# Queries and keys of three attentions: projected densely and split once, then spread by products with zero-one matrices

### What does this kernel compute?

```python
# ffn, "rope" in the kernel: all keys, rotary positions
q = (src @ Wq).reshape(Bb, Tt, H, DH).transpose(0, 2, 1, 3)
k = (src @ Wk_c @ Wk).reshape(Bb, Tt, H, DH).transpose(0, 2, 1, 3)
v = (src @ Wv_c @ Wv).reshape(Bb, Tt, H, DH).transpose(0, 2, 1, 3)
q = _apply_rope(q, sin, cos)
k = _apply_rope(k, sin, cos)
attn = jnp.einsum('bhqd,bhkd->bhqk', q, k) / np.sqrt(DH).astype(np.float32)
attn = jax.nn.softmax(attn, axis=-1)
sa = jnp.einsum('bhqk,bhkd->bhqd', attn, v)
...
# attn_b, "causal"
q = (x @ Wq.T).reshape(B, S, H, hd).transpose(0, 2, 1, 3)
k = (x @ Wk.T).reshape(B, S, H, hd).transpose(0, 2, 1, 3)
...
scores = jnp.where(mask, scores, jnp.finfo(scores.dtype).min)
p = jax.nn.softmax(scores, axis=-1)
...
# L1 attn_a, "band": 16 keys to either side, with biases, and one token that sees all
Q = (hidden_states[:, 1:] @ wq.T + bq).reshape(b, sq, H, D)
K = (hidden_states @ wk.T + bk).reshape(b, s, H, D)
...
scores = jnp.where(valid[None, None, :, :], scores, -1e+30)
attn = jax.nn.softmax(scores, axis=-1)
```

### What does the change do?

The padded weights and `spread` are gone from the ffn, causal and band attentions (the window attention keeps its own way). Queries and keys are made densely by one fp32 product each (128 rows for all 16 heads). ACT rounds each to fp32r (high part) and DVE subtracts that from the whole (low part), once for an attention; the parts lie in `ks`. For each group two fp32r products with 32-row slices of a zero-one matrix `pick` add the high and low parts in the 32-row blocks. ACT copies the queries from PSUM to `qs`, and the key blocks from PSUM straight to `km`; DVE copies two blocks of group 0. Group 3's keys wait in `ks` and are copied to `km` by ACT and POOL after group 0's pairs are scored. The order of the projections is keys first in causal and band. In the ffn the first dense product is that of the compressed keys and values. The nine zero products that stood between the first four projections and the first score are moved ahead of the projections in the ffn, and dropped in the others. Waits for `split_ready` become waits for the copies that empty the same bank. Not shown are renamed semaphores of the norm, memory sizes and signal counts.

```diff
-    spread = np.zeros((P, G, P))
-    for g in range(G):
-        for j in range(J):
-            for d in range(HD):
-                for part in range(PARTS):
-                    spread[(J * g + j) * HD + d, g, 32 * j + HD * part + d] = 1.0
-    c["spread"] = spread.reshape(P, -1)
+    pick = np.zeros((2, 2, P, P))
+    for row in range(P):
+        at = 32 * (row // HD % J) + row % HD
+        for key, lowest in enumerate((2, 1)):
+            for part in range(PARTS):
+                pick[key, int(part == lowest), row, at + HD * part] = 1.0
+    c["pick"] = pick.transpose(2, 0, 1, 3).reshape(P, -1)
...
-    a["cb_wq"], a["cb_wk"] = pad_cols(n("L0_attn_b_Wq").T), pad_cols(n("L0_attn_b_Wk").T)
+    a["cb_wq"], a["cb_wk"] = n("L0_attn_b_Wq").T, n("L0_attn_b_Wk").T
...
-    a["lo_wq"], a["lo_wk"], a["lo_wv"] = pad_cols(w[:P].T), pad_cols(w[P:2 * P].T), w[2 * P:].T
-    a["lo_bqk"], a["lo_bv"] = bias_cols(b[:P], b[P:2 * P]), b[2 * P:].reshape(1, P)
+    a["lo_wq"], a["lo_wk"], a["lo_wv"] = w[:P].T, w[P:2 * P].T, w[2 * P:].T
+    a["lo_bqk"], a["lo_bv"] = b[:2 * P].reshape(2, P).T, b[2 * P:].reshape(1, P)
...
+        parts_of = lambda key, low: ks[:, 2 * key + low, :]
...
+        def order_of(kind):
+
+            pair = (0, 1) if kind == "rope" else (1, 0)
+            return [(g, key) for g in range(G) for key in pair]
+
+        def keys_ready(g, j):
+
+            if g == 0:
+                return ("km_act", j + 1) if j < 2 else ("km_beside", j - 1)
+            if g < G - 1:
+                return "km_act", 2 + J * (g - 1) + j + 1
+            return ("km_act", 2 + J * (G - 2) + j + 1) if j < 2 else ("km_beside", 2 + j - 1)
+
+        def taken(g, key):
+
+            if not key:
+                return ("queries_ready", g + 1),
+            if g == G - 1:
+                return ("keys_kept", 1),
+            return (keys_ready(g, 1), keys_ready(g, J - 1)) if g == 0 else (keys_ready(g, J - 1),)
...
+            def spread_parts(kind, order, i, bank):
+
+                g, key = order[i]
+                seen = [k for _, k in order[:2]].index(key) + 1
+                rows = rows_of(g)
+                if i >= 6 and kind != "band":
+                    for name, n in taken(*order[i - 6]):
+                        pe.wait_ge(*due(name, n))
+                pe.wait_ge(*due("high_ready", seen))
+                mm(bank, pick[rows, key, 0, :], parts_of(key, 0)[rows, :], stop=False)
+                pe.wait_ge(*due("low_ready", seen))
+                mm(bank, pick[rows, key, 1, :], parts_of(key, 1)[rows, :], start=False).then_inc(sig["proj_ready"], 1)
...
+                order = order_of(kind)
                 if kind == "rope":
 
+                    mm(six[2][0:64, :], w["ff_wc"], h).then_inc(sig["rope_in"], 1)
                     mm(six[0], w["ff_wq"], h).then_inc(sig["rope_in"], 1)
                     mm(six[1], w["ff_wqs"], h).then_inc(sig["rope_in"], 1)
-                    mm(six[2][0:64, :], w["ff_wc"], h).then_inc(sig["rope_in"], 1)
                     pe.wait_ge(*due("kvc_done", 1))
                     mm(six[4], w["ff_wk"], kvc[0:32, :]).then_inc(sig["rope_in"], 1)
                     mm(six[5], w["ff_wks"], kvc[0:32, :]).then_inc(sig["rope_in"], 1)
+                    fill(FILL_KEYS, six[3])
+                else:
+                    mm(six[0], w[pre + "_wk"], h).then_inc(sig["rope_in"], 1)
+                    mm(six[1], w[pre + "_wq"], h).then_inc(sig["rope_in"], 1)
 
                 def project(i):
-                    g, key = i // 2, i % 2
-                    bank = banks[:, PROJECTION_BANKS[i], :]
-                    if i >= 6:
-                        pe.wait_ge(*due("split_ready", i - 5))
-                    cols = slice(g * P, (g + 1) * P)
-                    if kind == "rope":
-                        pe.wait_ge(*due("rope_done", key + 1))
-                        lhsT, rhs = late["spread"][:, cols], (rk if key else rq)
-                    else:
-                        lhsT, rhs = w[pre + ("_wk" if key else "_wq")][:, cols], h
-                    mm(bank, lhsT, rhs).then_inc(sig["proj_ready"], 1)
+                    spread_parts(kind, order, i, banks[:, PROJECTION_BANKS[i], :])
 
                 def project_values():
-                    pe.wait_ge(*due("split_ready", 3))
+                    for name, n in taken(*order[2]):
+                        pe.wait_ge(*due(name, n))
                     for t in range(NT):
                         o = banks[:, VALUES_BANK, t * P:(t + 1) * P]
                         tile = slice(t * P, (t + 1) * P)
@@ -747,9 +780,10 @@
 
                 def score_for_max(i):
                     g, qt, j = i // (NT * J), i % (NT * J) // J, i % J
-                    if i % (NT * J) == 0:
-                        pe.wait_ge(*due("km_act", 2 * (g + 1)))
-                        pe.wait_ge(*due("km_pool", 2 * (g + 1)))
+                    if i % GROUP == 0:
+                        pe.wait_ge(*due("queries_ready", g + 1))
+                    if qt == 0:
+                        pe.wait_ge(*due(*keys_ready(g, j)))
...
+                    if g == 0:
+                        for name, n in taken(*order[PROJECTION_BANKS.index(7)]):
+                            pe.wait_ge(*due(name, n))
...
-                fill(FILL_KEYS, six[1])
                 for u in range(UNITS + GROUP + LAG):
 
                     first = G * steps if u < GROUP + LAG else pairs_at(kind, u)[0] if pairs_at(kind, u) else first
                     held = first >= steps and first % steps in (1, 2, 3) and u >= GROUP + LAG
                     n = v["warm"][0 if u < GROUP + LAG else 1]
                     if u == 1:
-                        pe.wait_ge(*due("split_ready", 4))
+                        for name, n in taken(*order[3]):
+                            pe.wait_ge(*due(name, n))
                     if n and not held and u >= 1:
...
             def attend_band():
 
+                order = order_of("band")
+                mm(banks[:, 0, :], w["lo_wk"], h).then_inc(sig["rope_in"], 1)
+                mm(banks[:, 1, :], w["lo_wq"], h).then_inc(sig["rope_in"], 1)
+
                 def project(i):
-                    g, key = i // 2, i % 2
                     if i >= 4:
-                        pe.wait_ge(*due("split_ready", i - 3))
-                    lhsT = w["lo_wk" if key else "lo_wq"][:, g * P:(g + 1) * P]
-                    mm(banks[:, 4 + i % 4, :], lhsT, h).then_inc(sig["proj_ready"], 1)
+                        for name, n in taken(*order[i - 4]):
+                            pe.wait_ge(*due(name, n))
+                    spread_parts("band", order, i, banks[:, 4 + i % 4, :])
 
                 def project_values():
-                    pe.wait_ge(*due("split_ready", 5))
+                    for name, n in taken(*order[4]):
+                        pe.wait_ge(*due(name, n))
                     for t in range(NT):
                         o = banks[:, 4, t * P:(t + 1) * P]
                         mm(o, h[:, t * P:(t + 1) * P], w["lo_wv"], stop=False)
@@ -1040,13 +1081,15 @@
                 def scores(n):
                     g, qt = n // NT, n % NT
                     if qt == 0:
-                        pe.wait_ge(*due("km_act", 2 * (g + 1)))
-                        pe.wait_ge(*due("km_pool", 2 * (g + 1)))
+                        pe.wait_ge(*due("queries_ready", g + 1))
                     if n >= 2:
                         pe.wait_ge(*due("max_done", n - 1))
                     a, e = band_range(qt)
                     z = qt * (P + 2 * WIN)
                     for jp in range(2):
+                        if qt == 0:
+                            for j in (2 * jp, 2 * jp + 1):
+                                pe.wait_ge(*due(*keys_ready(g, j)))
                         o = banks[:, 2 * (n % 2) + jp, 0:2 * (e - a)]
                         mm(o, qs[:, g, qt * P:(qt + 1) * P], km[:, g % 3, 2 * jp:2 * jp + 2, a:e], stop=False)
                         m = mm(o, ident_b[:, :], bc(mask_b["band_qk"][:, z:z + e - a], 1, 2), start=False)
@@ -1054,6 +1097,9 @@
 
                 def maxima_to_rows(g):
                     pe.wait_ge(*due("mst_ready", g + 1))
+                    if g == 0:
+                        for name, n in taken(*order[7]):
+                            pe.wait_ge(*due(name, n))
                     if g >= 2:
                         pe.wait_ge(*due("cn_ready", g - 1))
                     for t in range(NT):
@@ -1143,7 +1189,6 @@
 
                 for i in range(4):
                     project(i)
-                fill(FILL_KEYS, six[1])
...
+            def first_keys(kind, bank):
+
+                i = order_of(kind).index((0, 1))
+                dve.wait_ge(*due("proj_ready", i + 1))
+                for j in range(2, J):
+                    r = rows_of(j)
+                    dve.tensor_scalar(km[r, 0, j, :], bank(i)[r, :], late["split_cols"][r, 2:3], None, ALU.add)\
+                        .then_inc(sig["km_beside"], 1)
+
```

(161 more changed lines are left out.)

18 lines of the change are left out of this document (8 added, 10 removed).

### Where does the old version spend its time?

One profiled execution on the slowest core, in us unless ns is written; L12 is line 12 of the kernel. 1 busy time (PEld: TensorE's weight loads), 2 busy tenths in 40 slices (PEclk: granted clock), 3 DMA queues, 4 the chain that ended last, 5 costly groups with the idle time before them and its releaser, 6 DMA issues.

```text
span 851.9 us, 10656 instructions; the slowest of 8 cores (840.9 to 851.9 us)
## 1 busy us (share of the span) xinstructions
PE 745.1 (87%) x4193; PEld 380.4 (45%) x4193; DVE 425.8 (50%) x851; ACT 326.9 (38%) x493; POOL 101.5 (12%) x126
## 2 busy tenths in 40 slices
PE   6566869999797999889997889999999898889998
PEld 2454343444333555344444346653444455534443
DVE  2773254985263665278825535434422378534322
ACT  3655312466321455254663035424022365341121
POOL 1258701000000100010000011010000431000000
PEclk9665887999898999999998989979999988799999
DMA  3001880000000000000000020000000000000000
GB/s 67 1 3 46 227 264 0 1 1 1 0 1 0 1 1 1 1 1 1 0 1 1 0 100 1 1 1 0 1 0 0 1 1 1 1 2 0 1 0 13
DMA packets 10070, 15.81 MB, mean 19 GB/s; under 512 B 3970, under 2 KB 6788, under 8 KB 9508
## 3 DMA queue, kind: packets, MB, share of 16 engines
q1 hardware_dynamic: 10020, 15.13, 6.0%
HBM read 14.86 MB, written 0.26 MB: 18 GB/s over the span
## 4 chain that ended last, share of the span: by engine, by line
PE 69%; DVE 14%; issue 7%; ACT 6%; POOL 3%; POOLq 1%; DMA 0%; ACTq 0%; SPq 0%; DVEq 0%; PEldq 0%
PE banks L665 63%; DVE work L1628 5%; POOL delta L2526 2%; ACT L2078 2%; ACT work L2078 2%; ACT delta L2078 1%; PE banks L809 1%; PE banks L700 1%; DVE hT L1506 1%; ACT sq L2078 1%; POOL kept L2475 1%; PE banks L769 1%; POOLq L624 1%; PE banks L815 1%; PE banks L685 0%
## 5 line engine op out<-in xcount | busy, mean ns | idle before, releaser
L2078 ACT ACTIVATE work<-banks 128x512 f32<-128x512 f32 (+8 forms) x261 | 173.2, 682 | 278.4 <-PE banks L665 271.6
L665 PE MATMUL banks<-work,weights 128*128 128x512 f32 (+1 forms) x432 | 211.4, 618 | 7.3 <-DVE work L1838 2.3
L665 PEld LDWEIGHTS banks<-work,weights 128*128 128x128 f32 (+1 forms) x432 | 80.8, 197 | 104.8 <-issue 87.5
L1628 DVE TENSOR_REDUCE work<-banks 128x1 f32<-128x512 f32 (+3 forms) x192 | 113.2, 620 | 28.6 <-PE banks L665 27.5
L665 PE MATMUL banks<-km,qs 128*128 128x512 f32 (+5 forms) x224 | 95.1, 451 | 7.8 <-DVE work L1628 2.7
L1896 DVE TENSOR_TENSOR work<-work,banks 128x512 f32<-128x512 f32 x64 | 44.0, 688 | 100.5 <-ACT work L2078 76.9
L665 PE MATMUL banks<-hT,weights 128*128 128x512 f32 x156 | 81.7, 633 | 2.3 <-ACT work L2078 1.2
L665 PE MATMUL banks<-qa,km 128*128 128x512 f32 (+5 forms) x256 | 71.9, 374 | 0.4
L665 PE MATMUL banks<-delta 32*32 32x32 f32 (+6 forms) x1124 | 45.6, 269 | 25.8 <-ACT delta L2078 8.7
L665 PEld LDWEIGHTS banks<-km,qs 128*128 128x128 f32 x224 | 41.7, 191 | 51.9 <-DVE work L1628 34.8
L665 PE MATMUL banks<-work,kept 128*32 128x512 f32 (+6 forms) x640 | 60.1, 445 | 0.9 <-ACT work L2078 0.8
(11 more groups left out here) (277 smaller groups left out, 777.7 us busy)
## 6 DMA issues: line engine op xcount, KB each, us to landing
weights<-in_mo_gate SPq DMA_DIRECT2D x1, 2048.0 KB
weights<-in_mo_up SPq DMA_DIRECT2D x1, 2048.0 KB
weights<-in_mo_down SPq DMA_DIRECT2D x1, 2048.0 KB, 9.0
weights<-in_ff_w SPq DMA_DIRECT2D x1, 1024.0 KB
delta<-in_band_qk SPq DMA_DIRECT2D x1, 320.0 KB, 3.8
delta<-in_band_kq SPq DMA_DIRECT2D x1, 320.0 KB, 3.9
xT<-in_x SPq DMA_DIRECT2D x1, 256.0 KB, 2.8
delta<-in_de_wr_stats SPq DMA_DIRECT2D x1, 256.0 KB, 4.7
```

Of the source, the lines that this page charges most:

```text
L665: return pe.matmul(o, lhsT, rhs, start=start, stop=stop, skip_group_check=True)
L1628: dve.tensor_reduce(mx[:, g % 2, n:n + 1], s1[:, i % 2, 0:e - a], AX.X, ALU.max)\
L2078: return act.activation(o, i, fn, **k)
```

### How fast was the old version?

| | |
|---|---|
| median of 3 runs | 856.77 us (851.88 to 860.33) |
| the profiled execution | 853.67 us, span of its slowest core (core 3) 851.9 us |
| spans of the cores | 840.9 to 851.9 us |
| mean granted TensorE clock, core 3 | 0.912 of full speed |

### Did it help?

Slower: a run takes 3.4% more time than it did.

| | before | after |
|---|---|---|
| median | 854.53 us (4 runs, 851.88 to 860.33) | 885.92 us (4 runs, 885.45 to 886.88) |
| ratio | | 1.0345, 95% interval 1.03 to 1.0391 |
| span of the profiled core | 851.9 us (core 3) | 885.1 us (core 4) |
| mean granted TensorE clock in the profiled run | 0.908 to 0.925 by core | 0.847 to 0.880 by core |

The account below looks back on a forecast made before the run. It took VectorE's maxima to bound the first group, with ScalarE the chain at the start. Gains of 4.5, 5.5, 4 and 1 us made 15, less 3 for the clock, leaving 12: 845 us, 833 to 857 with 8 chances in 10.

Parts of the forecast that it names:

- 15 us of gain: Four attention starts: second ffn 4.5 us, first ffn 5.5, band 4 and causal 1, together 15 us.
- 3 us for the clock: All four attentions: 3 us subtracted in all for TensorE idling without the nine zero products, leaving 12 us of gain.
- TensorE idles nearly 3 us in each attention: Attention starts: waiting for eight copies idles TensorE nearly 3 us each, without the nine zero products; 3 us subtracted in all.
- the price from a norm: After 2.33 us of idleness, two records that take 0.86 us elsewhere took 2.08, read as the clock's lower level.
- the maxima run back to back from the second score on: Second ffn, first group: 15 maxima without combinations between them end near 381.7 instead of 386.2, 4.5 us gained.
- The combinations that I counted as 3 us of gain on VectorE: Each attention: eight combinations of about 0.75 us removed from VectorE, four of them among the first maxima.
- the second score of the second ffn 13.2 us behind the norm: Second ffn: second score at 371.3, about 0.6 us earlier than before, after waiting for the copies of projection 3.
- band gains 4 us: Band: first exponential at about 517 instead of 521.03, 4 us gained.
- the alternation of ScalarE and VectorE: Attention starts: ScalarE's rounding and VectorE's combination give way to copies; in band the alternation ends sooner, 4 us gained.
- causal gains 1 us: Causal: second score waits two us longer but its maxima are shorter, 1 us gained.
- The way to the other side: Each attention: lower clock for some ten microseconds, maxima wait for TensorE, 5 us lost, 866 us; slower by over 1% 0.09.

### Why was the prediction wrong?

The main cause of the measured slowdown (885.92 against 854.53 us, ratio 1.0345): at the start of four attentions the change replaces 128-row products by products that use 32 of TensorE's rows, and takes the nine zero products away or puts them ahead of that work. The granted clock then falls to its lower level, 1.2 GHz, and on core 3 stays there for some 14 to 20 us in each. The four stretches from the end of the norm to the end of the first group's maxima grow on core 3 from 104.6 to 129.7 us, 25.1 us. Three runs show it from both sides. With zero products put back into the waits, and the 32-row products kept, the kernel took 864.07 us beside 859.38 of the kernel before, and the four stretches 105.0 us. With no zero products added, but the products with the zero-one matrix widened to 128 rows of mostly zero matrices, the four stretches took 110.8 us; a kernel that differs from this one only in that these products have 32 rows took 133.4.

The sum of the prediction was 15 us of gain less 3 us for the clock. Both terms failed. The clock cost about 25 us on core 3 (129.7 against 105.0 in the four stretches). And with the clock kept up nothing of the gain was there, 105.0 us against 104.6 before the change, although VectorE was busy 62.3 us in these stretches instead of 72.0.

- **The prediction: TensorE idles nearly 3 us in each attention, that lowers the clock, and 3 us are lost in all.** The holes were there (3.58 us in the second ffn, 3.04 us in causal). The size was wrong by a factor of eight, and the reason was at most a part. With the wait moved so that TensorE had no hole, the clock of the second ffn fell to 0.50 in the middle of unbroken work and stayed there for over 15 us with TensorE busy at least 4.96 of 5 us. With the nine zero products taken out of the kernel before, where the products have 128 rows, holes of up to 1.9 us cost 0.74% (865.84 us against 859.38). I took the price from a norm, where TensorE resumed with 128-row work and the clock was up again within about 4 us. There the clock had been at 0.50 from 267 us on, ahead of the idle time (267.9 to 270.2), so that row did not show what the idle time alone brings about.
- By the Trainium skill, page TensorE: Matmul & The Clock Gate, section Part 1: The HAM clock gate, the gate is set by how busy the engine has been recently. Taken as the busy share of the profile this doesn't hold here: at 5.00 of 5 us busy the clock stayed at 0.50 with 32-row products, and was 1.00 at 3.56 of 5 us with 128 rows. The measurement decides.
- The Trainium skill, in the same page (TensorE: Matmul & The Clock Gate) under "Loop structure matters more than you think", warns of long waits between matmuls. Removing the zero products from the kernel before agrees with it: 4.1 us lost in the second ffn.
- **The prediction: the maxima run back to back from the second score on, one every 0.64 us.** This was wrong apart from the clock. Beside its maximum a unit (one score) also holds three zero products and two of the 32-row products. With the clock at 1.00, that is with zero products in the waits, units 2 to 6 came every 1.22 us, the maximum waiting 0.53 us for TensorE each time, not every 0.64 us; at the lower clock every 2.11 us. The combinations that I counted as 3 us of gain on VectorE had stood in time that the projections on TensorE needed anyway.
- **The prediction: the second score of the second ffn 13.2 us behind the norm.** It came at 15.1 us on core 4. The first score came at 10.9 us instead of 10.2, the first six records of the stage taking 3.65 us there (with zero products in the waits, on core 3, they took 2.99 us and the score came at 10.15). The copies of the keys from PSUM with a bias took 0.68 us each on ScalarE, not 0.63; what the rest of the delay is made of was not isolated.
- **The prediction: band gains 4 us, since the alternation of ScalarE and VectorE ends sooner.** It ends sooner, but with the nine zero products put back and the clock kept at 1.00 band's stretch took 17.74 us, before the change 17.67, and the first exponential came 19.1 us behind the norm instead of 19.4. TensorE was busy throughout from 5 us behind the norm (5.00 of 5 us), and the first score came 1.3 us later than before the change, because dense product, rounding, subtraction and the 32-row products stand in a row ahead of the zero products and of it.
- **The prediction: causal gains 1 us.** With zero products in the waits and a mean granted clock of 0.98 it took 24.3 us, 2.2 more than before.
- **The way to the other side that the prediction named**, the lower level lasting some ten microseconds in each attention while the maxima wait for TensorE, was the right one. It was priced at 866 us; it took 886. Its own term, 5 us lost in each of four attentions, gives 877 us beside the 856.8 of before, not 866, and the four stretches lost 5.6 to 7.6 us each. It had been given too small a chance, since nothing in the sum had asked what TensorE does after the hole.

What stays open: why causal took 2.2 us more at the full clock, and why both expert parts are up to 1.7 us longer after the change. How much of the loss the holes, the missing zero products and the 32-row products each make was not separated, only that filling the holes with zero products or widening the products is enough to avoid most of it. In the changed code the wait's loop also overwrites the width of the zero products of the second unit (6 or 2 columns instead of 128). Its share wasn't measured alone, but the kernel with 128-row products has it too and kept the clock up.

### What carries over to other kernels?

When a change cuts the rows that a product uses, or drops products that did nothing but keep TensorE busy, price the granted clock first: here some 2 us of 32-row products, with a hole or narrow work and more 32-row products behind them, were followed by 14 to 20 us at half speed, though the engine looked fully busy. Products widened by zero rows kept the clock up, but they are not free: the first eight took 2.84 us with 128 rows and 2.40 with 32 in the second ffn, and 2.11 against 1.38 us in band. And before an operation taken off one engine is counted as a gain, add up what the other engines do in the same unit.

### What did the runs show of the hardware?

The granted clock does not follow the busy share that the profile prints. In band, in two kernels that differ only in the rows of the products with the zero-one matrix, 5.00 of 5 us busy went with a clock of 0.50 where the products used 32 rows, and 3.56 of 5 us busy with 1.00 where they used 128, although 96 of the 128 rows of each matrix were zero. Products of zeros kept the clock up too: with them in the waits the mean granted clock of core 3 over the four stretches was 0.94 to 1.00, while the 32-row products were unchanged.
